# GpSimd gathers of a mixture-of-experts block, held back in four groups

## Chip, cores and metric

The kernel runs on one core of a Trainium2 chip. The metric is the device time of one execution in microseconds (us); the figure for a kernel is the median of its runs. TensorE is called PE in the views, VectorE DVE, ScalarE ACT, GpSimd POOL, and SyncE, which issues most DMAs, SP.

## The reference, cut to what matters

The input is 8 batches of 512 tokens of width 256. A pre-normed causal attention adds its result to x; a pre-normed feed-forward part adds its own. Only the second part matters here:

```
shared = silu(x @ shared_w_gate.T) * (x @ shared_w_up.T) @ shared_w_down.T   # inner width 704
shared = shared * sigmoid(x @ shared_gate_w.T)
rw, sel = top_k(softmax(x @ gate_w.T), 2); rw = rw / rw.sum(-1)              # 16 experts, two per token
h = silu(g) * h                                                            # per expert, inner width 128
expert_out = einsum('nef,efd,ne->nd', h, w_down, combine)
out = expert_out + shared                                                  # and the residual is added
```

## The kernel before

The program has an attention part and a feed-forward part (`build_ffn`). 4096 tokens are 32 tiles of 128 tokens (NT = 32), four tiles to a batch (TB = 4). The feed-forward part has three stages, all with matmuls split into three partial products (`exact_product`, lines 191 to 193).

First half: the shared expert for batches 0 to 3. PE runs `shared(b)`: six steps (FT = 6) of gate and up products (512 columns each), then the transposes of the next batch's input (line 1411), then the down projection, all six steps for four tiles (256 columns each), into banks 6 and 7. The last matmul of tile 1 and that of tile 3 each raise `down_ready` by one, so that it stands at 2(b+1) when the down projection of batch b has ended. Meanwhile DVE works out for each token its two slots among the rows of the experts' tiles (`slots`), and GpSimd scatters the tokens' rows to those slots in DRAM.

Middle stage (`tiles`): 80 tiles of 128 rows go through their experts; the results go to `yg_dram`.

Second half: the shared expert for batches 4 to 7, in the same order as the first half. Beside it the experts' rows are brought back and added. GpSimd, once all of `yg_dram` is written, gathers for each tile m from 0 to 31 and each of the two choices c one block of 128 rows into `back[:, m, c, :]` by an indirect DMA (line 1091), 64 in all, of 128 KB each. It waits before tile m only for tile m - 4 to have landed (`gathered[m % TB]`). `back` has a place of its own for each tile and choice. DVE multiplies by the routing weight and adds (line 1311), two instructions a tile, `add_first(m)` and `add_second(m)`; the first waits until both blocks of the tile have landed.

Where these additions stand in DVE's stream is written out by hand. In `shared` DVE does for each step the product with silu (line 1287) and the low part of h (line 1290), then calls `beside(j - 1)`; after the sixth step it splits the next batch's transposes (line 1260), calls `beside(FT)`, and adds the shared result of the batch to x1 (line 1305, four instructions, `y_done`). `beside` is `add_old(j)`, and `TILES_BESIDE[b][j]` says how many tiles it adds, so j runs from 0 to 6. In the last batch `add_old(6)` also handles the last four tiles, which belong to batch 7: four firsts, then four seconds, into x1.

```
for m in tiles_beside(b, j):  ...  add_first(m); add_second(m)
if j == FT and not more:
    for m in range(NT - TB, NT): add_first(m)
    for m in range(NT - TB, NT): add_second(m)
```

SP has one order too: for each batch it loads x1 (line 971, after the store of the batch before has left x1), a stored shared result (`load_y1`, line 1027) and the next batch's normed input (line 967), then stores a finished earlier batch each time its fourth tile is added (line 1042), then stores this batch's shared result (line 1047). For batch 7 the last two stores are halves of the output (line 1051), each after two of the four instructions of line 1305.

Of the kernel before, what the change touches and what calls it, by code (L numbers as in the profile page):

```python
# [6 lines left out]
B, S, D = 8, 512, 256  # L7
# [805 lines left out]
FT = (FF + P - 1) // P  # L813
# [16 lines left out]
FIRST = 4  # L830
PARITY = B // 2
EXPERTS_FROM = [0, 0, 5, 10, 16]
TILES_BESIDE = {4: (0, 1, 1, 1, 1, 1, 2), 5: (1, 1, 1, 1, 1, 1, 1), 6: (1, 1, 1, 1, 1, 1, 1), 7: (1, 1, 1, 1, 1, 1, 1)}
assert sum(sum(v) for v in TILES_BESIDE.values()) == NT - TB


def tiles_beside(b, j):

    counts = [n for batch in range(FIRST, B) for n in TILES_BESIDE[batch]]
    first = sum(counts[:7 * (b - FIRST) + j])  # L840
    return range(first, first + TILES_BESIDE[b][j])

# [11 lines left out]
def build_ffn(nc, ctx, stacks, projected, w_lo, logits_all, top, index, slots, experts_of_four, weight, gate, x1_dram, xn2_dram, xg_dram, yg_dram, y1_dram,  # L854
# [9 lines left out]
    def sem(name):  # L864
        return ctx.enter_context(nc.semaphore(name))
# [46 lines left out]
    down_ready, y_done = sem("down_ready"), sem("y_done")  # L912
# [147 lines left out]
    @block.gpsimd  # L1060
    def _(pool):

        xg_rows, yg_rows = (v.rearrange("n p d -> (n p) d") for v in (xg_dram, yg_dram))
        pool.iota(iota_e[:, :], pattern=[[1, E]], base=0, channel_multiplier=0, allow_small_or_imprecise_dtypes=True).then_inc(consts_done, 1)
        pool.iota(iota_t[:, :], pattern=[[1, MOE_TILES]], base=0, channel_multiplier=0, allow_small_or_imprecise_dtypes=True).then_inc(consts_done, 1)
        pool.memset(ones[:, :], 1.0).then_inc(consts_done, 1)
        pool.memset(earlier[:, :], 1.0).then_inc(consts_raw, 1)
        pool.wait_ge(consts_raw, 1)

        pool.affine_select(out=earlier[:, :], in_=earlier[:, :], compare_op=ALU.is_gt, fill=0.0, base=0,  # L1070
                           pattern=[[1, P]], channel_multiplier=-1).then_inc(consts_done, 1)
        pool.memset(one_col, 1.0).then_inc(consts_done, 1)
        pool.wait_ge(slots_ready, 1)
        for n in range(NT):
            b, t = divmod(n, TB)
            if t == 0:
                pool.wait_ge(rows_in[b % 2], 16 * (b // 2 + 1))
            for c in range(2):
                pool.indirect_dma_start(out=xg_rows, out_offset=bass.IndirectOffsetOnAxis(ap=slots[:, c, n:n + 1], axis=0),  # L1079
                                        in_=srow[:, b % 2, t, :], in_offset=None).then_inc(scattered[b % 2], 16)  # L1080
        for par in range(2):
            pool.wait_ge(scattered[par], SCATTERS * PARITY)
        for n in range(FOUR):
            pool.wait_ge(moe_out[n], 4 * TILE_PAIRS)
        pool.wait_ge(m_xT, TILE_PAIRS)

        for m in range(NT):
            if m >= TB:
                pool.wait_ge(gathered[m % TB], 32 * (m // TB))
            for c in range(2):  # L1090
                pool.indirect_dma_start(out=back[:, m, c, :], out_offset=None, in_=yg_rows,  # L1091
                                        in_offset=bass.IndirectOffsetOnAxis(ap=slots[:, c, m:m + 1], axis=0)).then_inc(gathered[m % TB], 16)
# [496 lines left out]
```

## Time and profile before

| what | value |
|---|---|
| median of 3 runs | 855.08 us (853.25, 855.08, 858.61) |
| profiled execution, its own time | 858.7 us |
| its span, first to last instruction | 857.0 us |
| mean granted TensorE clock | 0.951 |
| PE busy | 750.3 us, 88% |
| DVE busy | 523.9 us, 61% |
| ACT busy | 401.4 us, 47% |
| GpSimd busy | 359.9 us, 42% |

The profiled execution took 1.7 us more than its span and 3.6 us more than the median. Times in the views are microseconds from the start of the span. PE's busy time counts overlapping, pipelined matmuls.

### The profile page before, as it was taken

How to read it: one execution, taken by the hardware profiler on the slowest of the kernel's cores; microseconds unless marked ns; L12 is line 12 of the kernel's file. 1: busy time of each engine (PE TensorE's matmuls, PEld its weight loads, DVE VectorE, ACT ScalarE, POOL GpSimd, SP SyncE). 2: the span in 40 equal slices, each digit the busy share in tenths (PEclk: the TensorE clock that was granted, in tenths of full speed). 3: DMA queues.
4: the chain of work that ended last, by engine and by line, in shares of the span. 5: the costliest groups of instructions: out<-in, count | busy, mean ns of one | idle time of the engine just before them, and what ended most of it. 6: DMA issues, size and time to landing. Idle time of an engine off the chain costs nothing. (4 is left out here: it accounts for less than half of the span.)

```text
span 857.0 us, 16360 instructions
## 1 busy us (share of the span) xinstructions
PE 750.3 (88%) x5618; PEld 569.0 (66%) x5619; DVE 523.9 (61%) x1158; ACT 401.4 (47%) x777; POOL 359.9 (42%) x658
## 2 busy tenths in 40 slices
PE   2589899999999999999887587989679999999997
PEld 1355466575666656666454367868579999988886
DVE  6267777677776768766670349445634445456667
ACT  3116656546655556646556132433435556542232
POOL 4305437283472835625374023767700000057771
PEclk9879999999999999999887868999979999999999
DMA  5659366483755738466111221877645555467864
GB/s 148 236 211 321 143 222 224 167 296 130 250 194 209 261 124 282 138 242 228 61 59 51 86 74 62 301 238 240 239 158 155 181 183 160 134 203 242 265 200 137
DMA packets 102500, 159.67 MB, mean 186 GB/s; under 512 B 7712, under 2 KB 78368, under 8 KB 98208
## 3 DMA queue, kind: packets, MB, share of 16 engines
q1 hardware_dynamic: 96288, 141.99, 49.6%
q0 software_dynamic: 6144, 16.79, 5.7%
q8 instruction: 41, 0.67, 0.3%
q14 instruction: 27, 0.22, 0.1%
HBM read 86.66 MB, written 71.83 MB: 185 GB/s over the span
## 5 line engine op out<-in xcount | busy, mean ns | idle before, releaser
L609 DVE TENSOR_REDUCE neg_max<-ps_w 128x1 f32<-128x512 f32 (+3 forms) x352 | 201.0, 633 | 67.5 <-PE ps_w L711 67.3
L546 ACT ACTIVATE probs<-ps_w 128x512 f32<-128x512 f32 x320 | 167.5, 610 | 32.2 <-PE ps_w L724 31.3
L408 POOL TENSOR_TENSOR pool_scratch<-minus_half 1x1 f32<-1x1 f32 x190 | 34.8, 183 | 263.7 <-ACT probs L546 223.6
L1091 POOL DMA_INDIRECT ex<-yg_dram,slots x64 | 64.5, 1009 | 155.6 <-DMA yg_dram<-y 136.4
L438 POOL TENSOR_SCALAR_AFFINE_SELECT probs<-probs 128x256 f32<-128x256 f32 (+1 forms) x224 | 93.7, 429 | 0.0
L1079 POOL DMA_INDIRECT xg_dram<-srow,slots x64 | 68.0, 1063 | 52.2 <-DVE slots L1242 27.4
L735 PE MATMUL ps_w<-probs,v_aug 128*32 128x512 f32 (+3 forms) x1024 | 81.2, 460 | 5.9 <-POOL probs L438 5.8
L191 PE MATMUL ps_f<-stacks 128*128 128x512 f32 x176 | 72.5, 412 | 12.2 <-DVE xT_lo_f L1260 6.8
L1108 ACT ACTIVATE silu<-ps_f 128x512 f32<-128x512 f32 (+1 forms) x48 | 28.5, 594 | 103.7 <-PE ps_f L193 103.7
L192 PE MATMUL ps_f<-xT_lo_f,stacks 128*128 128x512 f32 x176 | 70.9, 403 | 0.0
L193 PE MATMUL ps_f<-stacks 128*128 128x512 f32 x176 | 70.6, 401 | 0.0
L735 PEld LDWEIGHTS ps_w<-probs,v_aug 128*32 128x32 f32 x1024 | 32.6, 114 | 51.9 <-issue 35.8
L1287 DVE TENSOR_TENSOR h<-ps_f,silu 128x512 f32<-128x512 f32 (+1 forms) x48 | 33.1, 690 | 46.2 <-ACT silu L1108 44.2
L711 PE MATMUL ps_w<-mask,ident 128*128 128x128 bf16 (+2 forms) x352 | 60.0, 253 | 0.0
L554 ACT ACTIVATE o_raw<-ps_w 128x512 f32<-128x512 f32 x32 | 19.1, 598 | 86.1 <-PE ps_w L735 86.1
L706 PE MATMUL ps_w<-stacks 64*128 64x256 f32 (+3 forms) x256 | 41.2, 367 | 17.3 <-DMA stacks<-qk_dram 10.5
L191 PE MATMUL ps_f<-stacks,h_hi 128*128 128x256 f32 (+1 forms) x192 | 54.8, 285 | 0.9 <-DVE h_lo L1290 0.9
L191 PE MATMUL ps_f<-ex,stacks 128*128 x160 | 48.7, 305 | 6.2 <-issue 3.9
L192 PE MATMUL ps_f<-w_lo,h_hi 128*128 128x256 f32 (+1 forms) x192 | 53.4, 278 | 0.0
L193 PE MATMUL ps_f<-stacks,h_lo 128*128 128x256 f32 (+1 forms) x192 | 53.4, 278 | 0.0
L589 DVE SCALAR_TENSOR_TENSOR projected<-ps_w,projected 128x512 fp32r<-128x512 f32 x32 | 22.1, 692 | 45.8 <-ACT projected L523 39.3
L191 PEld LDWEIGHTS ps_f<-stacks 128*128 128x128 f32 x176 | 34.0, 193 | 22.9 <-DVE h L1287 7.2
(167 smaller groups left out, 1839.6 us busy)
## 6 DMA issues: line engine op xcount, KB each, us to landing
qk_dram<-projected SPq DMA_DIRECT2D x96, 256.0 KB, 4.3
stacks<-qk_dram SPq DMA_DIRECT2D x16, 1024.0 KB, 6.1
xg_dram<-zeros SPq DMA_DIRECT2D x20, 512.0 KB, 10.5
srow<-xg_dram SPq DMA_DIRECT2D x40, 256.0 KB, 2.8
q_st<-qk_dram SPq DMA_DIRECT2D x8, 1024.0 KB, 4.8
k_st<-qk_dram SPq DMA_DIRECT2D x8, 1024.0 KB, 8.1
projected<-experts SPq DMA_DIRECT2D x16, 384.0 KB, 4.5
yg_dram<-projected SPq DMA_DIRECT2D x20, 256.0 KB, 2.2
```

What stands on the lines that cost most here:

```text
L191: pe.matmul(out, s_hi, m_hi, start=start, stop=False)
L192: pe.matmul(out, s_hi, m_lo, start=False, stop=False)
L193: return pe.matmul(out, s_lo, m_hi, start=False, stop=stop)
L408: ticks = Ticks(pool, pool_ticks, lambda: pool.tensor_tensor(out=pool_scratch[:, 0:1], in0=minus_half[0:1, 0:1], in1=minus_half[0:1, 0:1], ...
L438: masked = pool.affine_select(out=diagonal, in_=diagonal, compare_op=ALU.is_ge, fill=0.0, base=0, pattern=[[0, number], [1, P]], channel_m ...
L546: act.activation(probs[:, g, p * PAIR + half * BANK:p * PAIR + (half + 1) * BANK], ps_w[:, plan.bank(kind, which, half), :], ACT.Exp).then ...
L609: dve.tensor_reduce(out=neg_max[u][:, qt, first:first + len(heads)], in_=bank[:, 0:len(heads) * width].rearrange("p (h n) -> p h n", h=len ...
L706: pe.matmul(outs[half][:, i * width:(i + 1) * width], q_st[u][b % 2][rows, slot, qt * P:(qt + 1) * P], k_st[u][b % 2][rows, slot, 0:width] ...
L711: pe.matmul(blocks, ident16[:, :], mask16[:, :].unsqueeze(1).to_broadcast([P, len(heads), P]), start=False, stop=True)\
L735: made = pe.matmul(out[hh * STRIP:(hh + 1) * STRIP, kt * P:S], v_aug[b % 2][:, kt, group * GH + hh, :], probs[:, g, pair * PAIR + col:pair ...
L1079: pool.indirect_dma_start(out=xg_rows, out_offset=bass.IndirectOffsetOnAxis(ap=slots[:, c, n:n + 1], axis=0), in_=srow[:, b % 2, t, :], in ...
L1091: pool.indirect_dma_start(out=back[:, m, c, :], out_offset=None, in_=yg_rows, in_offset=bass.IndirectOffsetOnAxis(ap=slots[:, c, m:m + 1], ...
```

## The change

GpSimd gets one more wait before tiles 7, 14 and 21: `down_ready` must be at least 10, 12 and 14, which is when the down projections of batches 4, 5 and 6 have ended. The gathers so fall in four groups, of tiles 0 to 6, 7 to 13, 14 to 20 and 21 to 31. The additions of batches 5, 6 and 7 get the places that those of batch 4 have: none in step 0, two tiles in step 6 and one in each step between; as before, the last four tiles follow in step 6 of batch 7. Nothing else changes.

```
-TILES_BESIDE = {4: (0, 1, 1, 1, 1, 1, 2), 5: (1, 1, 1, 1, 1, 1, 1), 6: (1, 1, 1, 1, 1, 1, 1), 7: (1, 1, 1, 1, 1, 1, 1)}
+TILES_BESIDE = {b: (0, 1, 1, 1, 1, 1, 2) for b in range(FIRST, B)}
...
         for m in range(NT):
             if m >= TB:
                 pool.wait_ge(gathered[m % TB], 32 * (m // TB))
+            batch = FIRST + m // (FT + 1)
+            if m % (FT + 1) == 0 and FIRST < batch < B:
+                pool.wait_ge(down_ready, 2 * batch)
             for c in range(2):
```

## Rows read from the trace of the kernel before

**Rows 1.** Busy time in stretches of the second half: PE, PEld, DVE, ACT, POOL, clock, DMA
```profile
752.30:777.60 25.30, 24.97 (x146) 21.80 (x146) 14.35 (x27) 7.78 (x14) 16.96 (x17) 1.00 0.69 222
777.60:802.70 25.10, 25.03 (x148) 21.48 (x147) 18.47 (x36) 7.78 (x14) 19.20 (x20) 1.00 0.79 251
802.70:827.70 25.00, 25.00 (x147) 21.78 (x146) 16.82 (x33) 7.78 (x14) 19.32 (x19) 1.00 0.72 222
827.70:842.00 14.30, 14.30 (x63) 11.58 (x63) 8.37 (x16) 4.01 (x8) 9.06 (x10) 1.00 0.69 210
842.00:857.00 15.00, 9.66 (x78) 9.12 (x76) 11.52 (x25) 2.81 (x5) 0.00 (x0) 0.91 0.30 105
```
**Rows 2.** The line of the gathers: count, ns min/median/max, starts, landing
```profile
L1091 POOL DMA_INDIRECT ex<-yg_dram,slots x64: 942/947/1416, 755.8 to 838.4; - x64
DMA to landing us min/median/max: 2.7/4.0/7.2
```
**Rows 3.** GpSimd's instructions in order: start, us, idle before
```profile
755.77 0.99 POOL L1091 DMA_INDIRECT ex<-yg_dram,slots  x1 [136.40 <-DMA yg_dram<-y]
...
773.03 1.21 POOL L1091 DMA_INDIRECT ex<-yg_dram,slots  x1 [0.30 <-issue]
...
802.90 0.95 POOL L1091 DMA_INDIRECT ex<-yg_dram,slots  x1 [0.30 <-issue]
...
819.97 1.34 POOL L1091 DMA_INDIRECT ex<-yg_dram,slots  x1 [0.30 <-issue]
...
829.64 0.95 POOL L1091 DMA_INDIRECT ex<-yg_dram,slots  x1 [0.30 <-issue]
...
838.39 1.11 POOL L1091 DMA_INDIRECT ex<-yg_dram,slots  x1 [0.30 <-issue]
```
**Rows 4.** DVE's instructions in order, batches 6 and 7
```profile
820.40 0.68 DVE L1290 TENSOR_TENSOR h_lo<-h,h_hi 128x512 fp32r<-128x512 f32 x1
821.00 0.47 DVE L1311 SCALAR_TENSOR_TENSOR y<-ex,weight 128x256 f32<-128x256 f32 x1
...
827.20 1.66 DVE L1305 SCALAR_TENSOR_TENSOR projected<-ps_f,gate,projected 128x256 f32<-128x256 f32 x4 [1.47 <-PE ps_f L193]
...
838.20 0.48 DVE L1311 SCALAR_TENSOR_TENSOR projected<-ex,weight 128x256 f32<-128x256 f32 x1
...
848.45 0.48 DVE L1311 SCALAR_TENSOR_TENSOR y<-ex,weight 128x256 f32<-128x256 f32 x1
...
849.36 3.25 DVE L1311 SCALAR_TENSOR_TENSOR projected<-ex,weight,projected 128x256 f32<-128x256 f32 x8
852.65 1.66 DVE L1305 SCALAR_TENSOR_TENSOR projected<-ps_f,gate,projected 128x256 f32<-128x256 f32 x4
```
**Rows 5.** PE's last down matmuls of batches 6 and 7
```profile
827.50 0.27 PE L193 MATMUL ps_f<-stacks,h_lo 64*128 64x256 f32 x1
...
851.38 0.27 PE L193 MATMUL ps_f<-stacks,h_lo 64*128 64x256 f32 x1
```
**Rows 6.** GpSimd's first scatter, and DVE's instruction that released it
```profile
L1242 DVE CAST slots<-projected x1: 194/194/194, 526.1 to 526.1; 128x64 int32<-128x64 f32 x1
526.59 1.27 POOL L1079 DMA_INDIRECT xg_dram<-srow,slots  x1 [27.43 <-DVE slots L1242]
```
**Rows 7.** Landing of the gathers in 775 to 785, then in 832 to 840
```profile
DMA to landing us min/median/max: 2.7/3.0/4.2
DMA to landing us min/median/max: 3.7/3.9/4.2
```
**Rows 8.** The chain that ended last, from tile 6's gather to batch 5's transposes
```profile
773.03 5.18 DMA ex<-yg_dram,slots
...
785.24 7.99 DMA projected<-xn_dram
793.28 1.09 PE ps_f L1411 x8
```
**Rows 9.** DVE, end of batch 5
```profile
802.18 1.66 DVE L1305 SCALAR_TENSOR_TENSOR projected<-ps_f,gate,projected 128x256 f32<-128x256 f32 x4 [1.14 <-PE ps_f L193]
```

## The prediction

> **What bounds the kernel now.** The change touches only the second half of the feed-forward part, so I read that stretch alone: first the busy time batch by batch with the clock, then GpSimd's own instructions in order, then DVE's and PE's around the end, and last the chain that ended last.
>
> In batches 4 to 6 PE is busy for 24.97 of 25.30, 25.03 of 25.10 and 25.00 of 25.00 us, at the full granted clock of 1.00 (2.4 GHz) [rows 1]. All that a change can win there by removing stalls is 0.33 + 0.07 + 0.00 = 0.4 us. The last batch is PE's too up to about 842; after that PE's last matmul ends at 851.38 + 0.27 = 851.65 [rows 5], and DVE goes on until 852.65 + 1.66 = 854.31, with the eight additions of the last four tiles ahead of the four of line 1305 [rows 4]. So the tail belongs to DVE, and no wait stands between those eight and four.
>
> The reader is to see in GpSimd's rows that the gathers run without a stop, with 0.30 us between them, from 755.77 to 838.39 [rows 3]. The last starts 11.0 us before DVE begins the additions of the last four tiles at 849.36 [rows 4]. With the landing of 4.0 us by the median [rows 2] it is in at about 842.4, some 7 us early. That lead is what the change spends.
>
> **Part 1: the wait before tile 21.** It removes nothing and costs GpSimd no work; it moves 22 gathers (11 tiles, two each). Behind it in GpSimd's stream lies nothing but those gathers; behind them lie DVE's additions of tiles 21 to 31, and behind these the y additions (line 1305) and both output stores.
>
> The release is the end of batch 6's down projection, 827.50 + 0.27 = 827.77 [rows 5]. From the end of the releasing instruction to GpSimd's first indirect DMA the scatter shows 526.59 - (526.1 + 0.19) = 0.3 us [rows 6]. The first gather of the group so starts at 828.1.
>
> Their pitch: the last eight gathers of before start at 829.64 to 838.39, seven steps, 8.75 / 7 = 1.25 us [rows 3]. All 64 take 82.62 us for 63 steps, 1.31. The slowest stretch, 802.90 to 829.64 in twenty steps, gives 1.337. Twenty-one steps lie between the first and the last start of the group: 26.3 us at 1.25, 27.5 at 1.31, 28.1 at 1.337. I take the mean, 27.5, because the stretch holds both quiet steps and steps full of DVE additions, as the whole list does. Last start: 828.1 + 27.5 = 855.6.
>
> Its landing: the rows give 2.7 to 7.2 over all, 3.0 by the median where little else moves, 3.9 where two big loads run beside [rows 2, 7]. At 855.6 the DMA engines have nothing but the gathers, since the loads of batch 7 are long done and the store of batches' results is over; I take 2.9, near the quiet end. The last block is in at 858.5.
>
> Then DVE, in the order of the code: the first addition of tile 31 and the four seconds, five instructions. Eight of them take 852.65 - 849.36 = 3.29 us from start to start, 0.41 each [rows 4], so 2.05 us, to about 860.6 with the wake-up. From the first y addition to the end of the span before are 857.0 - 852.65 = 4.35 us [rows 4], unchanged. From the landing to the end that is 0.05 + 2.05 + 4.35 = 6.45 us. End: 858.5 + 6.45 = 864.95, that is 865.0, or 8.0 us more than 857.0.
>
> Shorter check: the span ended 4.35 us after the y additions began at 852.65; they now begin at 860.6, 8.0 us later.
>
> **Part 2: the additions in batch 7.** The two of tile 21 leave step 0 (both end before 838.20, the step 1 addition [rows 4]) and each following tile comes one step later, so that step 6, which begins at 848.45 [rows 4], has two tiles instead of one. That is 2 x 0.41 = 0.8 us more of DVE work in the tail. It costs nothing, because the additions of tiles 28 to 31 wait for gathers anyway; if that cover were gone (gathers in time) it would be the whole price, 0.8 us. The gathers of tiles 21 to 27 are nearly in time: the second block of tile 27 is the 14th of its group, starts at 828.1 + 13 x 1.31 = 845.1 and lands at 848 to 849. From tile 28 on DVE waits for each tile. DVE's products and low parts of h stand ahead of step 6 and are untouched, so PE's end at 851.65 stays, and the two down_ready waits of the y additions are long passed at 860.6. The store of batch 6's result is issued about 1 us later than before, at about 850.5, still well ahead of the last stores.
>
> **Part 3: the waits before tiles 7 and 14, and the additions of batches 5 and 6.** Batch 4's down projection ends at about 777.6, the boundary in [rows 1]. Group 2 then starts at 777.9, its 14th gather at 777.9 + 13 x 1.31 = 794.9, and lands by 798 to 799 with the quiet landing, 802.1 with the slowest of all. Tile 13's two additions take 0.8 us behind it. The y additions of batch 5 waited for PE until 802.18 before [rows 9]; with all but the slowest landings they still do. Group 3 does the same 25 us later, against 827.20 [rows 4]. A slip there has slack, too: batch 4's y additions only began about 1.6 us into batch 5 (779.2), held up by tile 6's gather of 5.18 us, and yet the load of normed input behind them, 7.99 us from 785.24, landed for the transposes at 793.28 [rows 8], which cost PE at most the 0.07 us of [rows 1]. Batch 5's y additions start about 0.5 us before batch 6 begins, so they may slip by 2 us before PE sees it. I count 0 for this part, with -0.4 us as the gain if every stall of PE went and +1 us as the loss if one landing is slow.
>
> SP's queue: each store of an earlier batch whose fourth tile is added one step later is issued one step later, and in batch 5 a `load_y1` stands behind it. The stored result it brings is first used by tile 12, which also comes one step later. Both move together; cost 0. The added wait commands themselves run on an engine that then idles; what the last one adds is in the 0.3 us of [rows 6].
>
> **A rule weighed.** One gather took 1.34 us instead of 0.95 where a low part of h began 0.43 us and an addition 1.03 us after its start (819.97 against 820.40 and 821.00) [rows 3, 4]. The Trainium skill, SBUF — State Buffer, section "SBUF: two separate sides", says that GpSimd and VectorE share a pair of ports as an exclusive lock, taken also by a VectorE instruction with two SBUF inputs against a GpSimd one that reads SBUF; the additions and the low parts are such instructions, and the trace agrees in this row, with 0.39 us. By it each addition that meets a gather would cost, and the change moves more gathers (22 instead of 14 or so) under batch 7's additions; that is the second rival.
>
> **Rivals.** *The gathers are not what ends last.* It needs the last four tiles landed by 849.4 to 852: 22 gathers in some 21 us, a pitch under 1 us, where no row has less than 0.94 + 0.30. Or the waits would not hold GpSimd, though before it was past tile 21 well ahead of 827.8 (the 37th of its gathers starts at 802.90 [rows 3], the 43rd is tile 21's first). The end would be 857.0 + 0.8 - 0.4 = 857.4 at best; to be faster by 1% something outside [rows 1] would have to give. Chance 0.06, half of it faster.
>
> *Collisions with the additions add up.* In place: GpSimd's pitch from 836 to 856. Price: 0.39 us per meeting [rows 3, 4]. If each of the eleven tiles had one, 11 x 0.39 = 4.3 us instead of the 1.3 us that the pitch of 1.31 holds over 1.25 in 21 steps: 3.0 us more, an end at 868.0 and 866.1 us as the median. It decides the 1% question from 0.6 us over my sum. Against it: from 850 on DVE waits for gathers, and its few additions come at a landing, not at will. Chance 0.10, slower.
>
> *A late y addition delays PE.* In batches 5 or 6 a gather lands late enough (over 2 us beyond part 3) that the next normed input comes late; PE's stall moves `down_ready` and everything behind it one to one. Price 1 to 3 us on top, 864.1 to 866.1. Nothing of [rows 9] speaks for it. Chance 0.06, slower for the most part.
>
> **How the numbers follow.** The profiled execution should read 865.0 + 1.7 = 866.7 us against 858.7. On the median the same 8.0 us give 855.08 + 8.0 = 863.1 us, 0.94% more. A measurement of this kernel tells about 1% from no change, and 1% is 8.6 us, 863.6: my sum lies just below that line. The ends of part 1: low with pitch 1.25 and landing 2.7, 828.1 + 26.3 + 2.7 + 6.45 = 863.5, +6.5; high with 28.1, landing 4.2 and another 0.4 us in the release, +10.2. With -0.4 and +1 of part 3 and some 1.5 us by which medians of this kernel wander, the range is 860.0 to 867.0, which takes in part of the second and the third rival. The forecast's own chance is 0.78, of which 0.48 within 1% and 0.30 above. With the rivals: faster 0.03, same 0.48 + 0.03 + 0.01 = 0.52, slower 0.30 + 0.10 + 0.05 = 0.45.
>
> **What the profile after would show.** GpSimd's gathers in four runs of 14, 14, 14 and 22 with three idle stretches ended by a PE matmul, of about 4, 7 and 7 us. The last run starts near 828.1 and its last gather near 855.6. DVE has idle time before line 1311 in the last 10 us, ended by the DMA of `ex<-yg_dram`, and the four of line 1305 begin near 860.6. PE's last matmul stays near 851.6. Wrong would be: PE's end moved by over 1 us, a last gather before 854 or after 857.5, or an end set by something else than tile 31.

## The result, and the profile after

In the first comparison, six runs each, the changed kernel took 862.42 us against 856.89 us, ratio 1.0066 with a 95% interval of 1.0036 to 1.0096. A second comparison with twelve runs of the changed kernel against 34 of the kernel before gave 864.96 against 856.42 us, ratio 1.0093 (1.0063 to 1.0124). The forecast was 0.94%, worked out on the median of 855.08 us that three runs of the kernel before had given. So the change costs about 0.7 to 0.9%, and the second interval does not exclude a little more than 1%.

The profiled execution of the changed kernel has a span of 858.9 us, only 1.9 more than the 857.0 of before. Read by itself that says little, because the two executions part long before the edited lines: the first gather starts at 750.05 here and at 755.77 before [rows 3], after streams of work that are the same. Over the 14 profiled executions of this study it starts anywhere from 748.2 to 756.7. The figure to compare is a stretch with both ends in the edited part. I call *tail* the time from the end of batch 6's last down matmul to the end of the span. Before it is 857.0 - 827.77 = 29.23 us [rows 5]. After, PE's rows give 821.52 + 0.27 = 821.79, so 858.9 - 821.79 = 37.11 us: 7.9 us more, where the prediction had 8.0.

PE's last down matmul of batch 6, changed kernel:

```profile
821.52 0.27 PE L193 MATMUL ps_f<-stacks,h_lo 64*128 64x256 f32 x1
```

GpSimd's instructions in order of time, changed kernel; the brackets give the idle time before and what ended it:

```profile
750.05 0.99 POOL L1094 DMA_INDIRECT ex<-yg_dram,slots  x1 [135.26 <-DMA yg_dram<-y]
...
772.79 0.94 POOL L1094 DMA_INDIRECT ex<-yg_dram,slots  x1 [4.68 <-PE ps_f L193]
...
797.82 0.94 POOL L1094 DMA_INDIRECT ex<-yg_dram,slots  x1 [7.25 <-PE ps_f L193]
...
822.57 0.95 POOL L1094 DMA_INDIRECT ex<-yg_dram,slots  x1 [6.99 <-PE ps_f L193]
...
837.56 1.13 POOL L1094 DMA_INDIRECT ex<-yg_dram,slots  x1 [0.30 <-issue]
839.00 1.34 POOL L1094 DMA_INDIRECT ex<-yg_dram,slots  x1 [0.30 <-issue]
840.65 1.21 POOL L1094 DMA_INDIRECT ex<-yg_dram,slots  x1 [0.30 <-issue]
...
849.66 0.94 POOL L1094 DMA_INDIRECT ex<-yg_dram,slots  x1 [0.30 <-issue]
```

These answer to [rows 3]: three idle stretches of 4.7, 7.3 and 7.0 us, each ended by a PE matmul, where before there was none. The last start is 849.66 - 821.79 = 27.9 us behind batch 6's down projection; before it was 838.39 - 827.77 = 10.6 us.

DVE's end, changed kernel, which answers to [rows 4]:

```profile
843.96 0.48 DVE L1314 SCALAR_TENSOR_TENSOR y<-ex,weight,y 128x256 f32<-128x256 f32 x1
844.97 0.48 DVE L1314 SCALAR_TENSOR_TENSOR projected<-ex,weight,projected 128x256 f32<-128x256 f32 x1 [0.53 <-DMA ex<-yg_dram,slots]
848.85 0.48 DVE L1314 SCALAR_TENSOR_TENSOR projected<-ex,weight,projected 128x256 f32<-128x256 f32 x1 [3.39 <-DMA ex<-yg_dram,slots]
849.86 0.48 DVE L1314 SCALAR_TENSOR_TENSOR projected<-ex,weight,projected 128x256 f32<-128x256 f32 x1 [0.53 <-DMA ex<-yg_dram,slots]
852.45 2.07 DVE L1314 SCALAR_TENSOR_TENSOR projected<-ex,weight,projected 128x256 f32<-128x256 f32 x5 [2.10 <-DMA ex<-yg_dram,slots]
854.55 1.66 DVE L1308 SCALAR_TENSOR_TENSOR projected<-ps_f,gate,projected 128x256 f32<-128x256 f32 x4
```

The reader is to see that the first addition of each of tiles 28 to 31 now waits for a gather, and that the last wait, for tile 31, stands directly ahead of the last five additions and the four additions of line 1305, called the y additions (line 1308 in the changed kernel). Before, eight additions ran without a gap. The last gather starts at 849.66 and DVE resumes at 852.45: landing 2.8 us.

PE lost nothing. In the changed kernel's stretches (columns as in [rows 1]) it is busy for all of batch 5 and batch 6 at a granted clock of 1.00:

```profile
771.90:797.10 25.20, 25.20 (x149) 21.94 (x148) 18.35 (x36) 7.77 (x14) 13.82 (x14) 1.00 0.69 223
797.10:821.80 24.70, 24.70 (x147) 21.50 (x147) 16.85 (x33) 7.77 (x14) 13.81 (x14) 1.00 0.60 192
```

### The profile page after: what moved, and what is told of

The parts are those of the page before. It is cut to its first block and busy times, and to the rows that moved or that the text cites. A ratio compares the mean times of both kernels' runs of the same rounds, so it can differ in the third digit from the quotient of the medians.

```text
span 858.9 us, 16362 instructions
## 1 busy us (share of the span) xinstructions
PE 746.2 (87%) x5617; PEld 567.9 (66%) x5619; DVE 524.5 (61%) x1158; ACT 401.6 (47%) x777; POOL 354.7 (41%) x658
## 5 line engine op out<-in xcount | busy, mean ns | idle before, releaser
L1079 POOL DMA_INDIRECT xg_dram<-srow,slots x64 | 64.6, 1010 | 53.1 <-DVE slots L1245 27.3
L191 PE MATMUL ps_f<-stacks 128*128 128x512 f32 x176 | 72.5, 412 | 11.6 <-DVE xT_lo_f L1263 7.1
L706 PE MATMUL ps_w<-stacks 64*128 64x256 f32 (+3 forms) x256 | 40.6, 363 | 17.5 <-DMA stacks<-qk_dram 10.8
```

Source lines behind the costliest of these rows:

```text
L191: pe.matmul(out, s_hi, m_hi, start=start, stop=False)
L706: pe.matmul(outs[half][:, i * width:(i + 1) * width], q_st[u][b % 2][rows, slot, qt * P:(qt + 1) * P], k_st[u][b % 2][rows, slot, 0:width] ...
```

## The experiments

Theory T: the tail grows because 22 gathers begin only after batch 6's down projection, and by nothing else; a pause of the gathers (a time in which GpSimd issues none) is free until the last of them lands later than DVE asks for it. Theory U: the tail grows, but something upstream of it (earlier in the execution) is given back, since the first comparison was 5.5 us and the tail 7.9. Smaller rivals: the shift itself costs, the first two waits share in the cost, the additions lengthen the gathers. The table gives, for each profiled execution, the last gather's start behind batch 6's down end, and the tail; ratios are against the kernel before on the same chip; b4, one execution of a kernel that leaves most of the sums out, has none.

| run | last gather at | tail us | ratio (95%) |
|---|---|---|---|
| before, first profile | 10.6 | 29.23 | |
| changed, first profile | 27.9 | 37.11 | 1.0066 (1.0036 to 1.0096) |
| a1_after, changed again | 27.9 | 37.13 | 1.0093 (1.0063 to 1.0124) |
| a2_before, before again | 10.7 | 29.14 | 0.9981 (0.9953 to 1.001) |
| a3_shift | 11.6 | 30.06 | 1.0026 (0.9995 to 1.0057) |
| a4_waits | 27.9 | 37.09 | 1.009 (1.0062 to 1.0118) |
| b1_wait21 | 28.3 | 37.38 | 1.0079 (1.0037 to 1.0121) |
| b2_wait7_14 | 21.4 | 30.83 | 1.003 (0.9996 to 1.0063) |
| b3_wait21_early | 21.4 | 31.19 | 1.0012 (0.9981 to 1.0043) |
| b4_thin_adds | 27.7 | 35.49 | |
| d1_short_pause | 18.9 | 30.13 | 1.0016 (0.9989 to 1.0043) |
| c1_adds_early | 10.8 | 28.02 | 0.9988 (0.9964 to 1.0012) |
| c2_xn_first | 11.6 | 29.23 | 0.9977 (0.9956 to 0.9997) |
| c3_both | 13.2 | 28.34 | 0.9966 (0.9949 to 0.9982) |

**The two kernels again.** No edit in either.

> The changed kernel once more, timed in five rounds. Theory T (the tail alone): from the last down matmul of batch 6 to the end of the span 37.1 us against 29.2 of before, so 7.9 us or 0.92% more in all, and the 0.66% of the first comparison is scatter. Rival U (something is given back upstream of the tail): the whole stays at 0.6 to 0.7%, 5 to 6 us, while the tail still shows 37.1.

> The kernel before against itself. Both theories: ratio 1.000 within its interval; its distance from 1 and the start of the second half in the trace (755.8 and 750.1 us in the two profiles so far) show how far equal streams of instructions wander.

The tail repeats to 0.1 us in both kernels, while the medians of the same code wander: a2 is the kernel before, its ratio is 0.9981 and its interval just takes in 1. The ratio 1.0093 of a1 is what the tail alone asks for, 7.9 / 856.4 = 0.92%, though its interval reaches down to the 0.6 to 0.7% of theory U. What speaks against U are the traces. From the first gather to batch 6's down end, the stretch ahead of the tail in which the edits act, it took 72.0 and 71.7 us in the two profiles of the kernel before, 71.7 in the first of the changed kernel and 71.8 in a4: at most 0.3 us is given back there. The 5.5 us of the first comparison lies within reach of 7.9 by its interval (0.36 to 0.96%).

The trace of a1 also shows one source of the wandering: this stretch took 75.1 us in it. Its chain of waits, from tile 6's gather on, answers to [rows 8]:

```profile
769.59 4.96 DMA ex<-yg_dram,slots
...
781.31 9.64 DMA projected<-xn_dram
790.99 1.69 PE ps_f L1414 x8
```

and the stretches around the wait, with the granted clock ahead of the last two columns:

```profile
790.00:794.00 4.00, 3.01 (x16) 3.01 (x17) 3.86 (x9) 1.96 (x4) 1.83 (x2) 0.67 0.80 270
794.00:798.00 4.00, 4.00 (x33) 4.00 (x33) 3.39 (x7) 0.00 (x0) 0.00 (x0) 0.91 0.38 135
```

The load of the next normed input took 9.64 us instead of 7.99, PE waited for it, and the granted clock had a mean of 0.67 and of 0.91, between the levels of 1.2 and 2.4 GHz, in the next two stretches of 4 us. Together some 3.3 us. The same chain is there in the kernel before [rows 8], where the load came just in time. Whether the change makes such a wait more frequent is open: PE's transposes waited for this load in a1 (1.89 us), b4 (0.28) and b2 (0.22), three of the six profiles with the waits before tiles 7 and 14, and in none of the other eight.

**The parts alone.** First the shift without waits, then the waits without the shift.

```
 a3_shift: TILES_BESIDE = {b: (0, 1, 1, 1, 1, 1, 2) for b in range(FIRST, B)}; no new wait
 a4_waits: TILES_BESIDE as before; the three waits
```

> Only the additions are shifted by a step, GpSimd waits for nothing new. Theory T: the cover of the two additions moved into step 6 of batch 7 is gone, they cost 0.8 us: ratio 1.001, tail 30.0 us. A rival in which the shift itself relieves DVE or the loads: below 0.998.

> The three waits are there, the additions stand where they stood. Theory T: tail 37.1 us, ratio 1.009, as with the shift, since DVE waits for tile 31 either way; the step 0 additions of batches 5 to 7 come 7.7 us after their batch begins and tile 7, 14 or 21 has landed by 5 to 6 us, so no stall. Rival: step 0 additions now wait and hold DVE's products, PE stalls in each batch, ratio over 1.012.

DVE's last rows of a3:

```profile
846.23 0.48 DVE L1311 SCALAR_TENSOR_TENSOR y<-ex,weight 128x256 f32<-128x256 f32 x1
...
847.14 3.25 DVE L1311 SCALAR_TENSOR_TENSOR projected<-ex,weight,projected 128x256 f32<-128x256 f32 x8
850.42 1.66 DVE L1305 SCALAR_TENSOR_TENSOR projected<-ps_f,gate,projected 128x256 f32<-128x256 f32 x4
```

No wait stands before the eight, as before, and the tail is 0.8 to 0.9 us longer: the price of two more additions in the tail, hidden in the full change. In a4 the tail is the full one without the shift. Its step 0 additions did not wait either; in batch 5 they start at 782.58, where GpSimd began that group at 775.72:

```profile
775.72 1.09 POOL L1094 DMA_INDIRECT ex<-yg_dram,slots  x1 [4.69 <-PE ps_f L193]
782.58 0.48 DVE L1314 SCALAR_TENSOR_TENSOR projected<-ex,weight 128x256 f32<-128x256 f32 x1
```

(first GpSimd's, then DVE's instructions in order of time.) In batches 6 and 7 they start at 807.64 and 832.39, again without a wait, where their groups began at 800.74 and 825.49. So the shift is no part of the cost, and wasn't needed against stalls in batches 5 to 7.

**Which wait.** Only the one before tile 21, then only the first two.

```
-            if m % (FT + 1) == 0 and FIRST < batch < B:
+            if m == 3 * (FT + 1):                               # b1_wait21
+            if m % (FT + 1) == 0 and FIRST < batch < B - 1:     # b2_wait7_14
```

> The additions shifted, but of the three waits only the one before tile 21. Theory T (only the last group's start counts): tail from batch 6's last down matmul to the end 37.1 us, as with all three (37.11 and 37.13), ratio near 1.009. Rival (the first two waits share in the cost): a shorter tail or a clearly smaller ratio.

> The additions shifted, waits before tiles 7 and 14 only, so that 36 gathers run from the end of batch 5's down projection on. Theory T: they start 24.3 us before batch 6's last down matmul, take 35 x 1.29 = 45.2 us, land 2.8 us later, that is 23.7 us after it, plus 6.45 us: 30.2 us of tail, just above the 30.06 that the shift alone has; ratio 1.001 to 1.004. Rival: the waits cost by themselves, ratio over 1.006.

GpSimd in b1, in order of time:

```profile
809.57 0.94 POOL L1094 DMA_INDIRECT ex<-yg_dram,slots  x1 [0.30 <-issue]
828.10 0.94 POOL L1094 DMA_INDIRECT ex<-yg_dram,slots  x1 [17.58 <-PE ps_f L193]
...
855.57 0.95 POOL L1094 DMA_INDIRECT ex<-yg_dram,slots  x1 [0.31 <-issue]
```

One pause of 17.6 us instead of three of 4.7, 7.3 and 7.0, and the same tail within 0.3 us. With the first two waits only, the last gather starts at 21.4 us and the tail is 30.83, of which 29.2 are before's and 0.8 to 0.9 the shift's: two pauses of 11.6 us in all cost 0.7 us.

**A pause that fits.** The first try put tile 21's wait at the third product of batch 6.

```
+            if m == 21: pool.wait_ge(h_done, 6 * FT + 3)    # b3, beside the first two waits
+            if m == 21: pool.wait_ge(h_done, 6 * FT + 5)    # d1, alone
```

> All as changed, but tile 21's wait is for the third product h of batch 6, some 15 us before its down projection ends. Theory T: the last gather lands about 15 us after that down projection's end instead of 30.6, earlier than DVE asks for it, so the tail is 30.1 us, the 0.9 us of the shift and nothing for the pause. Rival (any pause of the gathers costs its length): 15 us less lead would still cost; tail above 31.

This missed. The wait was already met when GpSimd came to it: the last group shows no idle stretch, and the kernel behaves as b2, with the last gather at 21.4 us and a tail of 31.19. I had placed the third product 15 us before the down projection's end and had not checked when GpSimd gets to tile 21. The run is of use only as a repeat of b2.

> The additions shifted, no wait before tiles 7 and 14, and before tile 21 a wait for the fifth product h of batch 6 (about 15.5 us after batch 5's last down matmul), so that the gathers pause once for some 8 us. Theory T (a pause is free while the last gather still lands before DVE asks for it): the last gather starts about 18 us after batch 6's last down matmul and lands at 21, DVE asks at 23.7, so the tail is 30.06 us as with the shift alone and the ratio 1.001 to 1.003. Rival (a pause costs its length, or half of it): tail 34 to 38 us, ratio 1.006 to 1.01.

GpSimd in d1, then DVE in d1, in order of time:

```profile
815.58 1.04 POOL L1093 DMA_INDIRECT ex<-yg_dram,slots  x1 [8.64 <-DVE h L1289]
...
842.93 0.94 POOL L1093 DMA_INDIRECT ex<-yg_dram,slots  x1 [0.30 <-issue]
```

```profile
846.65 3.25 DVE L1313 SCALAR_TENSOR_TENSOR projected<-ex,weight,projected 128x256 f32<-128x256 f32 x8
849.93 1.66 DVE L1307 SCALAR_TENSOR_TENSOR projected<-ps_f,gate,projected 128x256 f32<-128x256 f32 x4
```

The pause is 8.64 us, DVE doesn't wait for a gather, and the tail is 30.13 against 30.06 without any pause. So a pause is free as long as it fits the lead. In the runs with the shift, the tail is flat up to a last start of 18.9 us, 0.8 to 1.1 us higher at 21.4 (b2, b3), and 7.0 us higher at 27.9. With the last start at 21.4 DVE waits a little for tile 31, 0.58 us in b2 and 0.97 in b3. The row of b2:

```profile
853.01 2.07 DVE L1314 SCALAR_TENSOR_TENSOR projected<-ex,weight,projected 128x256 f32<-128x256 f32 x5 [0.58 <-DMA ex<-yg_dram,slots]
```

From 21.4 to 27.9, 6.4 us of start cost 37.11 - 30.83 = 6.3 us of tail against b2 and 5.9 against b3: close to one to one. Where the flat part ends is an estimate, as no run lies between 18.9 and 21.4. In a3 DVE asks for tile 31 about 2.1 us ahead of its y additions, (850.42 - 2.1) - 824.64 = 23.7 us behind batch 6's down end; less a landing of 2.8 to 3.4 us, as in the changed kernel and b3, that is a start at some 20.5 us.

**What lengthens single gathers.**

```
-  out=total, in0=back[:, m, c, :], in1=total or loaded[:, b, t, :]
+  out=total[:, 0:4], in0=back[:, m, c, 0:4], in1=total[:, 0:4] or loaded[:, b, t, 0:4]
```

> The changed kernel with every addition of gathered rows narrowed from 256 to 4 columns, so that the sums are left out for 252 of 256 columns. If the additions are what holds GpSimd: all 21 steps of the last group at 1.25 us, 26.25 us instead of 27.09, no gather over 1.0 us; tail 0.75 + 26.25 + 2.8 + 0.6 + 4.35 = 34.8 us. If the low parts of h or something else hold it: single gathers of 1.1 to 1.3 us remain.

GpSimd and then DVE in b4, in order of time:

```profile
838.60 1.12 POOL L1094 DMA_INDIRECT ex<-yg_dram,slots  x1 [0.30 <-issue]
840.03 1.41 POOL L1094 DMA_INDIRECT ex<-yg_dram,slots  x1 [0.31 <-issue]
841.75 0.94 POOL L1094 DMA_INDIRECT ex<-yg_dram,slots  x1 [0.30 <-issue]
```

```profile
838.22 0.68 DVE L1293 TENSOR_TENSOR h_lo<-h,h_hi 128x512 fp32r<-128x512 f32 x1
...
839.94 0.68 DVE L1293 TENSOR_TENSOR h_lo<-h,h_hi 128x512 fp32r<-128x512 f32 x1
...
840.93 0.68 DVE L1293 TENSOR_TENSOR h_lo<-h,h_hi 64x512 fp32r<-64x512 f32 x1
```

The group still takes 26.9 us (27.1 with whole additions), and the two long gathers left, 1.12 and 1.41 us, stand beside the low parts of h. The width of the additions accounts for 0.2 us of the group only: of the three long gathers of the changed kernel's last group the third, 1.21 us at 840.65, is gone, which began 0.10 us into an addition (840.55).

The 14 traces together show more than this pair. Gathers that began at least 0.11 us after the start of a low part or a full-width addition and at least 0.2 us before its end are 119 of the 896. Every one of them ended 0.81 to 0.84 us after the end of that instruction, whichever of the two kinds it was (60 low parts, 59 additions). The last gather of the kernel before is one: it starts at 838.39, 0.19 us into the addition of 838.20 to 838.68 [rows 4], and takes 1.11 us [rows 3]. A gather that meets neither takes 0.94 to 0.96, the very first of them 0.99. So both kinds hold a gather that begins while they run, and make it 0.1 to 0.4 us longer. The gathers of 1.27 to 1.35 us, 40 in number, are of another sort: a low part began 0.37 to 0.44 us after them, as in 839.00 of the changed kernel, while other gathers with a low part at such a distance took 0.94. What tells these apart is open, and no run took the low parts away.

The tail fell to 35.49, by 1.6 us, 1.3 of it because the five additions after the last landing now take 0.8 us instead of 2.1.

**Two edits of the kernel before.** The runs pointed at two things in the kernel before: its tail is DVE's, and PE can wait for the normed input.

```
 c1: TILES_BESIDE = {4: (0,1,1,1,1,1,2), 5: (1,1,1,1,1,1,2), 6: (1,1,1,1,1,2,2), 7: (0,1,2,1,1,1,2)}
     (tiles 28 to 31 are among these; they have no block of their own at the end any more)
 c2: in batches 5 and 6 of SP's second half, load_next_xn(b, more) stands ahead of load_x1(b)
```

> The kernel before, gathers unheld, with the additions drawn forward: 7, 8, 9 and 8 tiles in batches 4 to 7, the last four tiles no longer apart but in the steps of batch 7. If before's tail is DVE's: 5 tiles instead of 8 are added from batch 7's step 3 on, 6 x 0.41 = 2.5 us less, so that the y additions wait for PE's last down matmul and the tail is 29.2 - 1.8 = 27.4 us, ratio 0.998. If the tail were bound by PE or the stores already: 29.2.

> The kernel before, but in batches 5 and 6 SP issues the load of the next normed input ahead of the x1 load, which waits for the store of the batch before. If that load's late landing is one source of the scatter: it lands some 3 us sooner, PE never waits for it, and the median is 0 to 2 us lower (ratio 0.998 to 1.000); the tail stays 29.2 us. If the wait for it is rare: no difference that can be seen.

> Both edits of the last two on the kernel before: tail 27.4 us and no wait of PE for the normed input, ratio 0.996 to 0.998.

DVE's last rows of c1:

```profile
847.37 2.83 DVE L1311 SCALAR_TENSOR_TENSOR projected<-ex,weight,projected 128x256 f32<-128x256 f32 x6
850.24 1.66 DVE L1305 SCALAR_TENSOR_TENSOR projected<-ps_f,gate,projected 128x256 f32<-128x256 f32 x4
```

The tail is 28.02 and 28.34 us instead of 29.2: 0.8 to 1.2 won where 1.8 was expected. The two additions of one tile now follow each other directly, and they take 2.83 / 6 = 0.47 us each instead of 0.41. In c2 the load of the normed input is issued ahead of the x1 load and PE doesn't wait for it; its landing takes 6.7 us by the median of three (7.7 in a2, where PE didn't wait either). Together the median is 854.02 against 857.02, ratio 0.9966 (0.9949 to 0.9982), the only version here whose interval lies clear of 1 on the fast side by more than a trace. For c1 alone it takes in 1. For c2 alone it nearly does, and 0.9977 is hardly further from 1 than the 0.9981 of the kernel before against itself (a2). The traces account for a part of the 3.0 us of both edits only: 0.8 to 0.9 in the tail, and 0.2 to 0.5 from the first gather to batch 6's down end (71.5 us, against 71.7 and 72.0 before; 71.7 in c2 alone). Where the rest comes from isn't shown. How often PE's wait occurs over executions, and so how much of c2's gain comes from it, stays open.

## Why the prediction came out right

**The bound and the lead.** Right. The tail belonged to DVE and the gathers had a lead; d1 measured that it was free to be spent up to a last start of 18.9 us behind batch 6's down end, and b2 that at 21.4 it no longer was.

**Part 1, the wait before tile 21.** Right in kind, and b1 shows it is the whole cost. Term by term in the changed kernel: release to first gather 822.57 - 821.79 = 0.8 us, where I had 0.3 from the scatter; 21 steps 27.1, where I had 27.5; landing 2.8 against 2.9; landing to end 858.9 - 852.45 = 6.45, as worked out. The misses of +0.5 and -0.4 cancelled, which was luck. The reason given for the landing was weak: in 775 to 785, which I called quiet, the DMA share was 0.69, against 0.78 in 832 to 840. The sum, 37.1 from down end to end of span, was forecast as 865.0 - 827.77 = 37.2. That the median of 863.1 us came within 0.7 of the measured 862.42 owes something to luck too: the median of the kernel before moved up by 1.8 us between the two measurements, and the first comparison gave a difference of 5.5, not 8.0. The upper end of the range was also added up short: 855.08 + 10.2 + 1 + 1.5 is 867.8, not 867.0.

**Part 2, the shift.** Right: 0.8 us if the cover is gone (a3: 0.8 to 0.9), nothing with it (a4 against the full change: 37.09 and 37.11).

**Part 3, the first two waits.** Right for these profiles: b1 without them has no shorter tail, and from the first gather to batch 6's down end it took 71.7 us with them as without. The +1 us that I left for a slow landing did show in a run (a1, 3.3 us, more than I allowed), by the chain of tile 6's gather and the normed input. That chain begins ahead of the first wait, but its slow load (9.64 us from 781.31) runs beside the group that the wait held back, so the change's part in it is open.

**The rule weighed, and its rival.** Long gathers come back in each batch at the same place; the last group has three, of 1.13, 1.34 and 1.21 us. I had hung the rival on the additions, at 0.39 us a meeting; the group of 22 took 27.1 us, less than the mean pitch gave, and b4 shows that the additions' width matters by 0.2 us only. The price was read from a row (819.97) in which the low part, not the addition, comes first, and most meetings cost less or nothing. The rival was also counted too high: in the kernel before nine gathers start after batch 6's down end, not "14 or so". The Trainium skill, SBUF — State Buffer, section "SBUF: two separate sides", names a VectorE instruction with two SBUF inputs, against a GpSimd one that reads SBUF, and says that the one that starts first keeps the ports for its whole length. The low parts of h and the additions are such, and the 119 gathers above agree with it: they last 0.81 to 0.84 us beyond the end of the instruction that was there first. The 40 of 1.27 to 1.35 us don't follow it in a plain way, since there the gather's record begins first; 819.97, the row on which I said that the trace agrees, is one of them.

**The 1% question.** The sum lay just below the line, and the two comparisons, 0.66 and 0.93%, lie below it too, the second with an interval that reaches above it.

## What to carry to other kernels

Before you hold a queue of transfers back, work out its own length (here 21 steps of 1.29 us and a landing of 2.8) and the time at which its last result is asked for. Holding was free here up to the difference and cost about one to one beyond it. A grouping made for an even load leaves the remainder in the last group, here four extra tiles, and there no later work covers it. And compare a stretch with both ends in the edited part: here it repeated to 0.1 us where whole executions wandered by several.

## What the runs showed that I had not expected

GpSimd's first gather came 0.8 us after the releasing matmul's end in the changed kernel and in b1, against 0.3 us from a DVE instruction to the scatter [rows 6]. It isn't the releasing engine that makes the difference: in d1 a DVE instruction released the gather, h of line 1289 from 814.12 to 814.81, and the gather started at 815.58, again 0.8 us later. DVE's row of d1:

```profile
814.12 0.69 DVE L1289 TENSOR_TENSOR h<-ps_f,silu 128x512 f32<-128x512 f32 x1 [0.59 <-ACT silu L1110]
```

What makes the difference is open.

A wait of PE of 1.89 us in the middle of its busiest stretch (a1) was followed by a granted clock of 0.67 in the mean for 4 us and 0.91 for the next 4, so that it cost more than the wait itself, some 3.3 us; after the wait of 0.28 us in b4 the clock stayed at 1.00.
